# Modulated convolutions and a routed FFN on 8 cores: convolution weights loaded ahead of x, demodulation in two halves, corner blocks of R on a quarter array

## The chip, the cores and the metric

The kernel runs on the 8 NeuronCores of one Trainium2 chip, every core with 8 of the 64 batch rows. The metric is device microseconds of the slowest core. TensorE (PE) multiplies, and loads its weights on a track of its own (PEld); VectorE (DVE) and ScalarE (ACT) work on elements, GpSimd (POOL) does a few small things, SyncE (SP) issues the DMAs.

## What is computed

`x` is [64, 64, 1024], `cond_512` [64, 128]. Four modulated convolutions, each with weights of its own for every batch row, are followed by a dense layer with a routed low-rank part:

```python
def _layer(x, style, w, b, mw, mb, typ):          # 'same', 'upsample', 'same', 'downsample'
    s = style @ mw.T + mb
    weight = SCALE * w * s[:, None, :, None]
    demod = lax.rsqrt(jnp.sum(weight * weight, axis=(2, 3)) + EPS)
    weight = weight * demod[:, :, None, None]
    ...                                           # conv of length 3, with a blur where the length changes, + bias

logits = x_flat @ gate_w.T + expert_bias          # x_flat: output of the four layers, rows of 1024
one_hot = jax.nn.one_hot(jnp.argmax(logits, axis=-1), E)
base_out = jnp.einsum('bth,oh->bto', x, W_up)
z = jnp.einsum('nh,erh->ner', x_flat, lora_A)
delta = ...                                       # the chosen expert's z @ lora_B
return x + base_out + delta
```

## The kernel before

A core treats its 8 batch rows as 4 pairs (`PAIRS`); in a pair, row `a` (0 or 1) with its two halves of x, 64 channels each, fills 128 partitions. The layers are folded: layer 0 gives H (`first_h` for pair 0, `conv_h` for pair 1, `conv_h_middle` and `conv_h_outer` later), layers 1 to 3 with their blurs are multiplied into one set of taps R for each row (`first_q`, `first_r`, later `make_q`, `make_r`), and y is R applied to H (`first_y`, `conv_y`). y is transposed (`turn_y`) to YT, and `ffn(j, r, ...)` multiplies it with three column regions of the FFN weights; region 0 holds the gate and the low-rank A too. `route`, `turn_z` and `low_rank` add the chosen expert, `add` adds x and writes to OUT.

Pair 0 runs in float32. From pair 1 on every operand is split into a high part (written by ScalarE, `..._hi`, `split_x`, `h_split` and so on) and a low part (the difference, on VectorE), and three products replace one. The FFN weights are split likewise: `ffn_hi(r, half)` on ScalarE, `ffn_lo(r, c0)` on VectorE, 4 pieces for each region.

The start makes the scales. `modulate_x` gives s of layer 0 on TensorE, `modulate` those of all layers. The squared weights are summed over the taps (`square_w`, `sum_w`), `demod` multiplies the sums with the squared s, `variances`, `root` and `invert_root` make the demodulation `d_all` from it (a square root and one Newton step). From it come E3 (scale of T), E1, E2 and b0d. T0 (`first_t`) is the input of `first_q`, `first_q` that of `first_r`. The first H table is `h_tab` times s0 (`first_h_table`); V3 and V1 are blurred weights (`seed_v3`, `seed_v1` on ScalarE, `blur_...` on VectorE), from which t_const, r_tab and y_tab are filled. `edge_h`, `edge_u`, `edge_v` and `edge_y` compute the outermost columns apart. Dummy products (`keep_busy`) stand where TensorE would be idle at the start.

The order on each engine is written out by hand, one list of calls for each (lines 585 to 683 for ScalarE, 1008 to 1133 for VectorE, 1360 to 1464 for TensorE), and every engine does its list strictly in order; semaphores join them. SyncE issues the DMAs in the order of lines 318 to 349. On lines 332 to 337 it waits for two `ffn_lo(0, .)` before it loads the last half of region 2, for four before it loads lora_B, and then loads x of pair 2, which `x_differences(2, 0)` on VectorE waits for.

Of the kernel before, what the change touches and what calls it, by code (L numbers as in the profile page):

```python
# [20 lines left out]
def adaln_ffn_kernel(  # L21
# [65 lines left out]
    with ctx:  # L87
# [48 lines left out]
        with ExitStack() as early:  # L136
# [3 lines left out]
            w2_sum = early.enter_context(nc.sbuf_tensor("w2_sum", [P, L // 2, 2, C], F32))  # L140
# [46 lines left out]
        sP, dP = fB[0][:, 0:L * B], fB[0][:, L * B:2 * L * B]  # L187
# [14 lines left out]
        w_sq_ready, w2_sums, w2_ready = sem("w_sq_ready"), sem("w2_sums"), sem("w2_ready")  # L202
# [106 lines left out]
        def _(sp):  # L309
# [77 lines left out]
        def _(act):  # L387
# [220 lines left out]
            ffn_hi(0, 1)
            fill_y_table()
# [916 lines left out]
```

## Time and profile before

| | before |
|---|---|
| median of 3 runs | 113.61 us (112.78 to 115.59) |
| the profiled execution | 113.38 us |
| its span, slowest core (5) | 111.6 us |
| spans of the 8 cores | 110.2 to 111.6 us |
| TensorE busy | 106.7 us, 96% |
| VectorE, ScalarE busy | 81.3 and 60.6 us |
| granted clock | 1.000 (core 2: 0.997) |

The span goes from the first to the last instruction of a core; the execution's own time is 1.8 us longer. All times below count from the span's start. A float32 product appears as two records in the trace. A matmul's record is longer than its share of the engine, since records overlap; what one costs is read from start to start.

### The profile page before, as it was taken

The page shows a single profiled execution, that of the slowest core. Times are in us where ns is not written, and L with a number is a line of the kernel's source. Part 1 is how long each engine was busy: PE and PEld are TensorE (multiplying, and loading weights), DVE is VectorE, ACT ScalarE, POOL GpSimd, SP SyncE. Part 2 cuts the span into 40 slices and gives each one's busy share as a digit, 9 for nine tenths or more (in the row PEclk, how much of TensorE's full clock was granted, in tenths as well). Part 3 has the DMA queues.
Part 4 walks back from the last instruction along what each step waited for, and adds up shares of the span by engine and source line. Part 5 has one row for each costly group of instructions (what it writes and reads, how often), then busy time and mean ns, then how long its engine had stood idle before and what let it go on. Part 6 is the DMA issues. An engine that isn't in the chain of part 4 may idle for free.

```text
span 111.6 us, 1968 instructions; the slowest of 8 cores (110.2 to 111.6 us)
## 1 busy us (share of the span) xinstructions
PE 106.7 (96%) x715; PEld 101.9 (91%) x715; DVE 81.3 (73%) x190; ACT 60.6 (54%) x113; POOL 3.7 (3%) x26
## 2 busy tenths in 40 slices
PE   6997999999999999999999999999999999999990
PEld 6876789998998999999999999999999999999980
DVE  3138899979769999999999995998997803512301
ACT  5149897989699494689248635596526130200000
POOL 5001000002000000000000000000000000000000
PEclk9999999999999999999999999999999999999999
DMA  3799999978600000280047000000007500084021
GB/s 84 109 267 285 296 308 315 328 189 261 206 9 6 0 0 0 28 349 0 6 151 210 15 0 6 0 0 0 3 0 214 157 10 0 0 225 151 18 106 70
DMA packets 4185, 12.23 MB, mean 110 GB/s; under 512 B 432, under 2 KB 1072, under 8 KB 4176
## 3 DMA queue, kind: packets, MB, share of 16 engines
q1 hardware_dynamic: 4176, 12.10, 36.2%
q8 instruction: 6, 0.10, 0.4%
q14 instruction: 3, 0.02, 0.1%
HBM read 10.00 MB, written 2.10 MB: 108 GB/s over the span
## 4 chain that ended last, share of the span: by engine, by line
PE 86%; DMA 5%; DVE 4%; SPq 1%; issue 1%; DVEq 0%
PE f2B L1339 15%; PE f1B L1339 15%; PE f0B L1339 12%; PE yB L1312 8%; DMA wT<-conv_in 5%; PE qrB L1298 5%; PE tB L1325 3%; PE f1B L1236 3%; PE yB L1236 3%; PE qrB L1286 3%; PE h1B L1312 2%; PE h0B L1312 2%; PE h1B L1207 2%; PE h1B L1273 1%; PE h0B L1273 1%; PE h1B L1257 1%
## 5 line engine op out<-in xcount | busy, mean ns | idle before, releaser
L1339 PE MATMUL f2B<-WT,YT 128*128 128x384 f32 x96 | 18.3, 340 | 0.0
L1339 PE MATMUL f1B<-WT,YT 128*128 128x384 f32 x96 | 17.9, 338 | 0.0
L1339 PEld LDWEIGHTS f1B<-WT,YT 128*128 128x128 f32 x96 | 16.5, 188 | 0.1
L1339 PEld LDWEIGHTS f2B<-WT,YT 128*128 128x128 f32 x96 | 16.4, 188 | 0.1
L1339 PE MATMUL f0B<-WT,YT 128*128 128x292 f32 x96 | 14.0, 298 | 0.0
L1339 PEld LDWEIGHTS f0B<-WT,YT 128*128 128x128 f32 x96 | 13.1, 188 | 0.4 <-issue 0.2
L1312 PE MATMUL yB<-G,RR 128*128 128x256 f32 x72 | 9.6, 282 | 0.0
L1312 PEld LDWEIGHTS yB<-G,RR 128*128 128x128 f32 x72 | 9.0, 189 | 0.0
L491 ACT ACTIVATE YT<-tB 128x512 fp32r<-128x512 f32 x8 | 4.7, 592 | 7.6 <-PE tB L1325 7.6
L789 DVE SCALAR_TENSOR_TENSOR Y<-yB,d_all,mid 128x510 f32<-128x510 f32 x6 | 4.5, 749 | 5.2 <-PE yB L1312 5.2
L450 ACT ACTIVATE G<-H 128x771 fp32r<-128x771 f32 x6 | 5.1, 850 | 3.9 <-DVE H L753 3.9
L795 DVE TENSOR_TENSOR YT<-tB,YT 128x512 fp32r<-128x512 f32 x8 | 5.5, 685 | 2.4 <-ACT YT L491 2.4
L800 DVE TENSOR_TENSOR WT<-stage,WT 128x584 fp32r<-128x584 f32 (+1 forms) x8 | 6.6, 856 | 0.0
L1140 PE MATMUL f2B<-warm 128*128 128x128 f32 x22 | 5.4, 436 | 1.1 <-DVE warm L702 1.1
L496 ACT ACTIVATE zT<-tB 96x128 fp32r<-96x128 f32 x4 | 1.1, 272 | 9.7 <-PE tB L1346 9.5
L1298 PE MATMUL qrB<-Q,stat 128*128 128x256 f32 x45 | 6.1, 287 | 0.0
L1140 PEld LDWEIGHTS f2B<-warm 128*128 128x128 f32 x22 | 4.8, 329 | 1.1 <-DVE warm L702 1.1
L758 DVE TENSOR_TENSOR G<-H,G 128x771 fp32r<-128x771 f32 x6 | 5.7, 953 | 0.0
L782 DVE TENSOR_TENSOR RR<-R,RR 128x768 fp32r<-128x768 f32 x6 | 5.7, 951 | 0.0
L1298 PEld LDWEIGHTS qrB<-Q,stat 128*128 128x128 f32 x45 | 5.5, 189 | 0.1
L403 ACT ACTIVATE XS<-X,s 128x768 fp32r<-128x768 f32 x4 | 3.7, 929 | 3.2 <-DVE X L721 3.2
L501 ACT ACTIVATE WT<-stage 128x1168 fp32r<-128x1168 f32 (+1 forms) x4 | 5.3, 1331 | 0.0
(189 smaller groups left out, 200.7 us busy)
## 6 DMA issues: line engine op xcount, KB each, us to landing
rows<-x SPq DMA_DIRECT2D x4, 512.0 KB, 5.0
X<-x_pairs SPq DMA_DIRECT2D x3, 514.0 KB, 6.9
rows<-ffn_w SPq DMA_DIRECT2D x2, 768.0 KB, 13.9
stage<-ffn_w SPq DMA_DIRECT2D x2, 768.0 KB, 11.1
out<-rows SPq DMA_DIRECT2D x3, 512.0 KB, 3.7
stage<-ffn_w SPq DMA_DIRECT2D x2, 584.0 KB, 9.2
X<-x_first SPq DMA_DIRECT2D x2, 257.0 KB, 5.9
stage<-lora_b SPq DMA_DIRECT2D x1, 384.0 KB, 6.0
```

The costliest lines, as they stand in the source:

```text
L450: nc.scalar.activation(G[:, a, HI, :, 0:N + 1], h_planes(a), ACT.Copy).then_inc(h_hi, 1)
L491: nc.scalar.activation(YT[:, i % 2, HI, :, C * a:C * a + C], tB[:, :].rearrange("p (c o) -> p c o", o=C), ACT.Copy).then_inc(yt_hi, 1)
L501: nc.scalar.activation(ffn_part(HI, r, c0, c1), ffn_raw(r, c0, c1), ACT.Copy).then_inc(wt_hi, 1)
L758: nc.vector.tensor_tensor(G[:, a, LO, :, 0:N + 1], h_planes(a), G[:, a, HI, :, 0:N + 1].bitcast(F32), ALU.subtract).then_inc(h_lo, 1)
L782: nc.vector.tensor_tensor(RR[:, a, LO, :], R32[:, a, :], RR[:, a, HI, :].bitcast(F32), ALU.subtract).then_inc(r_lo, 1)
L795: nc.vector.tensor_tensor(yt[:, LO, :, :], tB[:, :].rearrange("p (c o) -> p c o", o=C), yt[:, HI, :, :].bitcast(F32), ALU.subtract).then_i ...
L800: nc.vector.tensor_tensor(ffn_part(LO, r, c0, c0 + 2), ffn_raw(r, c0, c0 + 2), ffn_part(HI, r, c0, c0 + 2).bitcast(F32), ALU.subtract).the ...
L1140: pe.matmul(bank[:, 0:P], warm[:], warm[:], start=True, stop=True)
L1236: mm = pe.matmul(y0B[a][:, N * f:N * f + N], R32[:, a, P * (3 - t):P * (4 - t)], h, start=(t == 0), stop=(t == 3))
L1298: mm = pe.matmul(dst[:, :, C * r:C * r + 2 * C], stat[:, w, R_TAB + t, :], Q[:, :, m, :].rearrange("p a (j f c) -> p f a j c", f=2, c=C)[: ...
L1312: mm = pe.matmul(dst, RR[:, a, w, P * taps[t]:P * taps[t] + P], G[:, a, m, g, t:t + N], start=(n == 0 and t == 0), stop=(n == 2 and t == 1))
L1339: mm = pe.matmul(fB[r][:, 0:n], YT[:, j % 2, w, c, :], WT[:, m, c, n0:n0 + n], start=(k == 0), stop=(k == FP - 1))
```

## The change

On SyncE wT (the convolution weights) is issued second, ahead of the H table and of the first half of x. The squares are divided anew by layers: ScalarE squares the weights of layers 0 and 2 on all 128 partitions at once and then those of layer 3, VectorE those of layer 1. Half 0 (layers 0 and 2) and half 1 (layers 1 and 3) each have their own sum, two products with 64 output columns (one for each half of the partitions, which takes the place of `copy_sums`), variance, root and inversion; half 1 goes to another bank. E3 is made after half 0, and E1, E2 after half 1. `modulate` stands ahead of all `first_h`, with 8 dummy products behind it where 6 stood ahead. In `first_r` the two corner blocks, of which only a 64 x 64 part is not zero, multiply that part alone. All three lists are written anew from the start to the end.

```diff
+    FULL, LOW, HIGH = slice(0, P), slice(0, C), slice(C, P)
+    R_PARTS = ((1, 0, 0, FULL, FULL), (2, 1, 1, FULL, FULL), (3, 0, 1, FULL, FULL), (0, 1, 0, LOW, HIGH), (4, 1, 2, HIGH, LOW))
...
             sp.dma_start(mod[:], mods).then_inc(l_mod, 16)
+            sp.dma_start(wT[:], conv_in).then_inc(l_conv_in, 16)
             sp.dma_start(h_tab32, conv_tabs[:, 0:2, :].rearrange("p t o -> p (t o)")).then_inc(l_h_tab, 16)
             sp.dma_start(x_cols(0, 0), x_first[0]).then_inc(x0_landed[0], 16)
-            sp.dma_start(wT[:], conv_in).then_inc(l_conv_in, 16)
...
-            def square_w():
+            def square_w(g):
                 act.wait_ge(l_conv_in, 16)
...
+                if g == 0:
+                    nc.scalar.activation(w_sq[:, 0:K, :], wT[:, 0:K, :], ACT.Square).then_inc(w_sq_ready, 1)
+                else:
+                    nc.scalar.activation(w_sq[C:P, K:2 * K, :], w3[C:P], ACT.Square).then_inc(w_sq_ready, 1)
...
+            def invert_root(g):
+                dve.wait_ge(var_ready, g + 1)
+                dve.wait_ge(root_ready, g + 1)
+                d, rt, v = (t[:, g::2, :] for t in (d_all, rt_tmp, var))
+                link(nc.vector.reciprocal(d, rt))
+                link(nc.vector.scalar_tensor_tensor(rt, d, -0.5, d, ALU.mult, ALU.mult))
+                link(nc.vector.tensor_tensor(rt, rt, v, ALU.mult))
+                nc.vector.scalar_tensor_tensor(d, rt, 1.5, d, ALU.add, ALU.mult).then_inc(d_ready, 1)
...
+            def demod(g):
                 pe.wait_ge(s_ready, 1)
...
+                pe.wait_ge(w2_ready, g + 1)
+                for e in range(2):
+                    mm = pe.matmul(dP[g][C * e:C * e + C, :], w2_sum[:, g, :], s_sq[:, g, :, :],
+                                   start=True, stop=True, skip_group_check=True)
                 mm.then_inc(d_psum, 1)
...
-                for t, (q, r) in enumerate(((1, 0), (0, 0), (1, 1), (0, 1), (1, 2))):
-                    mm = pe.matmul(qr_cols(0, a)[:, C * r:C * r + 2 * C], r_tab32[:, t, :],
-                                   Q0[:, a, :].rearrange("p (j f c) -> p f j c", f=2, c=C)[:, q],
-                                   start=(t == 0), stop=(t == 4), skip_group_check=True)
+                for t, q, r, rows, cols in R_PARTS:
+                    mm = pe.matmul(qr_cols(0, a)[cols, C * r:C * r + 2 * C], r_tab32[rows, t, cols],
+                                   Q0[rows, a, :].rearrange("p (j f c) -> p f j c", f=2, c=C)[:, q],
+                                   start=(t == 1), stop=(t in (3, 4, 0)), skip_group_check=True)
```

Three places of the lists follow. On TensorE, the start of the program from `modulate_x` to `first_r`; before (`h_tab` is the first H table, `T` T0, `Q` Q0, `w_sum` the summed squares):

```order
L1147 MATMUL f1B<-mod 64x8 x2
L1140 MATMUL f2B<-warm 128x128 x6
L1207 MATMUL h0B<-X,h_tab 128x256 x2
L1154 MATMUL f0B<-mod 64x8 x8
L1207 MATMUL h0B<-X,h_tab 128x256 x2
L1163 MATMUL f0B<-s_sq,w_sum 128x2x8 x2
L1207 MATMUL h1B<-X,h_tab 128x256 x4
L1171 MATMUL tB<-xs_edge,edge_in 128x80 x3
L1215 MATMUL qrB<-T,hq_tab 128x192 x2
L1215 MATMUL f0B<-T,hq_tab 128x192 x2
L1179 MATMUL tB<-h_edge,V1n 128x64 x3
L1223 MATMUL qrB<-Q,r_tab 128x128 x5
```

and now:

```order
L1162 MATMUL f1B<-mod 64x8 x2
L1168 MATMUL f0B<-mod 64x8 x8
L1155 MATMUL f2B<-warm 128x128 x8
L1177 MATMUL f0B<-s_sq,w_sum 64x16 x2
L1177 MATMUL f2B<-s_sq,w_sum 64x16 x2
L1221 MATMUL h0B<-X,h_tab 128x256 x4
L1221 MATMUL h1B<-X,h_tab 128x256 x2
L1229 MATMUL qrB<-T,hq_tab 128x192 x2
L1185 MATMUL tB<-xs_edge,edge_in 128x80 x3
L1229 MATMUL f0B<-T,hq_tab 128x192 x2
L1221 MATMUL h1B<-X,h_tab 128x256 x2
L1193 MATMUL tB<-h_edge,V1n 128x64 x3
```

`modulate`'s eight small products and the dummies have moved ahead of all `first_h`, the two halves of `demod` too, and the last `first_h` group behind both `first_q`.

On VectorE, from behind `r_odd_from_psum(0, 0)` to the fourth `ffn_lo` of region 0 (`WT<-stage`); before (`R<-f0B` are the odd taps of row 1, `TT` is `scale_t`, `v_edge` is `edge_v`, `stat<-r_tab` is `r_table_lo`, `stat<-hq_tab` is `q_table_lo`):

```order
L743 SCALAR_TENSOR_TENSOR TT<-t_const,E,TT 128x192
L800 TENSOR_TENSOR WT<-stage,WT 128x2x292
L863 TENSOR_TENSOR v_edge<-tB,E 128x48
L864 TENSOR_TENSOR v_edge<-tB,E 128x32
L868 TENSOR_TENSOR v_edge<-v_edge,v_bias 128x48
L869 TENSOR_TENSOR v_edge<-v_edge,v_bias 128x32
L800 TENSOR_TENSOR WT<-stage,WT 128x2x292
L1004 TENSOR_TENSOR stat<-r_tab,stat 128x640
L769 TENSOR_SCALAR R<-f0B,E 64x3x64
L770 TENSOR_SCALAR R<-f0B,E 64x3x64
L800 TENSOR_TENSOR WT<-stage,WT 128x2x292 x2
```

and now:

```order
L747 SCALAR_TENSOR_TENSOR TT<-t_const,E,TT 128x192 x2
L1011 TENSOR_TENSOR stat<-hq_tab,stat 128x256
L804 TENSOR_TENSOR WT<-stage,WT 128x2x292
L867 TENSOR_TENSOR v_edge<-tB,E 128x48
L868 TENSOR_TENSOR v_edge<-tB,E 128x32
L872 TENSOR_TENSOR v_edge<-v_edge,v_bias 128x48
L873 TENSOR_TENSOR v_edge<-v_edge,v_bias 128x32
L773 TENSOR_SCALAR R<-f0B,E 64x3x64
L774 TENSOR_SCALAR R<-f0B,E 64x3x64
L804 TENSOR_TENSOR WT<-stage,WT 128x2x292
L720 SCALAR_TENSOR_TENSOR XS<-X,s,XS 128x514
L804 TENSOR_TENSOR WT<-stage,WT 128x2x292 x2
```

Both `scale_t`, `q_table_lo` and the odd taps of row 1 now stand ahead of the second `ffn_lo`, and `split_x(1, 0)` (`XS`) ahead of the third; `r_table_lo` has gone behind.

On VectorE, a little later, from `q_split(1, 0)` (`Q`) to `yt_out(0, 1)`, the second `YT` row; before (`XS` is `split_x(1, 1)`):

```order
L748 SCALAR_TENSOR_TENSOR Q<-qrB,E,Q 128x256
L795 TENSOR_TENSOR YT<-tB,YT 128x8x64
L748 SCALAR_TENSOR_TENSOR Q<-qrB,E,Q 128x256
L716 SCALAR_TENSOR_TENSOR XS<-X,s,XS 128x514
L721 TENSOR_TENSOR X<-X 128x2x256
L800 TENSOR_TENSOR WT<-rows,WT 128x2x384
L795 TENSOR_TENSOR YT<-tB,YT 128x8x64
```

and now:

```order
L752 SCALAR_TENSOR_TENSOR Q<-qrB,E,Q 128x256 x2
L720 SCALAR_TENSOR_TENSOR XS<-X,s,XS 128x514
L799 TENSOR_TENSOR YT<-tB,YT 128x8x64
L804 TENSOR_TENSOR WT<-rows,WT 128x2x384
L725 TENSOR_TENSOR X<-X 128x2x256
L804 TENSOR_TENSOR WT<-rows,WT 128x2x384
L799 TENSOR_TENSOR YT<-tB,YT 128x8x64
```

`x_differences(2, 0)` (`X<-X`) still has one `ffn_lo` and `yt_out(0, 1)` behind it; the first FFN product on TensorE follows `yt_out(0, 1)` in both.

## Rows read from the trace of the kernel before

**Rows 1.** The page, its head and part 1: busy time, share of the span, instructions.

```profile
span 111.6 us, 1968 instructions; the slowest of 8 cores (110.2 to 111.6 us)
PE 106.7 (96%) x715; PEld 101.9 (91%) x715; DVE 81.3 (73%) x190; ACT 60.6 (54%) x113; POOL 3.7 (3%) x26
```

**Rows 2.** Chain that ended last, in order of time: start us, us, what.

```profile
2.11 5.98 DMA wT<-conv_in
...
32.37 1.43 PE h1B L1273 x12
33.80 1.07 PE f0B L1339 x6
...
38.11 2.40 PE f0B L1339 x18
...
108.50 0.19 PE f2B L1356
```

**Rows 3.** Timeline of VectorE: start us, us, engine line op out<-in xcount [idle before].

```profile
11.88 0.34 DVE L938 RECIPROCAL d_all<-rt_tmp 128x32 f32<-128x32 f32 x1
...
12.94 0.17 DVE L945 TENSOR_TENSOR E<-s,d_all 128x8 f32<-128x8 f32 x1
...
17.81 0.42 DVE L769 TENSOR_SCALAR R<-qrB,E 64x192 f32<-64x192 f32 x1
...
18.71 0.42 DVE L743 SCALAR_TENSOR_TENSOR TT<-t_const,E,TT 128x192 fp32r<-128x192 f32 x1
...
20.40 0.76 DVE L800 TENSOR_TENSOR WT<-stage,WT 128x584 fp32r<-128x584 f32 x1
...
22.82 1.44 DVE L800 TENSOR_TENSOR WT<-stage,WT 128x584 fp32r<-128x584 f32 x2
...
26.29 0.75 DVE L716 SCALAR_TENSOR_TENSOR XS<-X,s,XS 128x514 fp32r<-128x514 f32 x1
...
31.58 0.69 DVE L721 TENSOR_TENSOR X<-X 128x512 f32<-128x512 f32 x1 [1.63 <-DMA X<-x_pairs]
...
33.06 0.68 DVE L795 TENSOR_TENSOR YT<-tB,YT 128x512 fp32r<-128x512 f32 x1
```

**Rows 4.** Timeline of SyncE's queue: the issue of x for pair 2.

```profile
24.68 0.55 SPq L311 DMA_DIRECT2D X<-x_pairs  x1
```

**Rows 5.** Timeline of ScalarE at the start.

```profile
5.12 0.42 ACT L570 ACTIVATE stat<-hq_tab 128x256 fp32r<-128x256 f32 x1 [2.89 <-DMA hq_tab<-conv_tabs]
...
9.20 0.52 ACT L393 ACTIVATE V3R<-wT 128x384 f32<-128x384 f32 x1
```

**Rows 6.** Timeline of TensorE at the start (a count is of records, two per product).

```profile
3.90 2.93 PE L1140 MATMUL f2B<-warm 128*128 128x128 f32 x12
...
10.93 1.97 PE L1207 MATMUL h1B<-X,h_tab 128*128 128x256 f32 x8
12.83 0.89 PE L1171 MATMUL tB<-xs_edge,edge_in 64*128 64x80 f32 x6
13.80 0.89 PE L1215 MATMUL qrB<-T,hq_tab 128*128 128x192 f32 x4
14.52 0.81 PE L1215 MATMUL f0B<-T,hq_tab 128*128 128x192 f32 x4
15.45 0.88 PE L1179 MATMUL tB<-h_edge,V1n 64*128 64x64 f32 x6
16.26 1.38 PE L1223 MATMUL qrB<-Q,r_tab 128*128 128x128 f32 x10
17.48 1.28 PE L1223 MATMUL f0B<-Q,r_tab 128*128 128x128 f32 x10
18.59 0.79 PE L1188 MATMUL tB<-u_edge,v_tab 128*128 128x72 f32 x6
19.22 1.94 PE L1236 MATMUL yB<-H,R 128*128 128x256 f32 x8
```

**Rows 7.** Timeline of VectorE on core 4: its wait for x.

```profile
29.83 0.70 DVE L721 TENSOR_TENSOR X<-X 128x512 f32<-128x512 f32 x1 [0.24 <-DMA X<-x_pairs]
```

More of the change, by code:

```diff
@@ L1017, in _ @@
             scale_s23()
-            variances()
+            square_w()
+            sum_w(0)
             blur_v3()
-            invert_root()
-            scales_e3()
+            sum_w(1)
+            blur_v1()
+            variances(0)
+            h_sum_table()
+            invert_root(0)
+            scales_e3()
+            variances(1)
+            first_t()
+            invert_root(1)
+            h_sum_table_lo()
+            blur_v1n()
             scales_e1_e2()
-            first_t()
+            edge_biases()
@@ L1024, in _ @@
             edge_h_scale()
-            blur_v1n()
-            q_table_lo()
+            h_table_lo()
             first_q()
-            scale_t(1, 0)
-            edge_biases()
             edge_u()
             r_odd_from_psum(0, 0)
+            scale_t(1, 0)
             scale_t(1, 1)
+            q_table_lo()
             ffn_lo(0, 0)
             edge_v()
+            r_odd_from_psum(0, 1)
             ffn_lo(0, 2)
-            r_table_lo()
-            r_odd_from_psum(0, 1)
+            split_x(1, 0)
@@ L1038, in _ @@
             ffn_lo(0, 4)
             ffn_lo(0, 6)
+            r_table_lo()
             edge_y()
             ffn_lo(1, 0)
-            split_x(1, 0)
             ffn_lo(1, 2)
             q_split(1, 0)
-            yt_out(0, 0)
             q_split(1, 1)
             split_x(1, 1)
+            yt_out(0, 0)
+            ffn_lo(1, 4)
             x_differences(2, 0)
-            ffn_lo(1, 4)
+            ffn_lo(1, 6)
             yt_out(0, 1)
+            r_odd_from_psum(1, 0)
             ffn_lo(2, 0)
+            r_sums(1, 0)
@@ L1052, in _ @@
             ffn_lo(2, 2)
-            ffn_lo(2, 4)
-            r_odd_from_psum(1, 0)
-            x_differences(2, 1)
+            r_odd_from_psum(1, 1)
+            r_sums(1, 1)
             scale_t(2, 0)
             h_differences(1, 0)
-            r_sums(1, 0)
-            r_odd_from_psum(1, 1)
+            x_differences(2, 1)
+            scale_t(2, 1)
             h_differences(1, 1)
-            r_sums(1, 1)
+            r_split(1, 0)
             h_split(1, 0)
-            r_split(1, 0)
@@ L1093, in _ @@
+            x_differences(3, 0)
+            r_odd_from_psum(2, 0)
+            h_differences(2, 0)
+            h_from_psum(2, 1)
+            x_differences(3, 1)
+            r_sums(2, 0)
+            r_odd_from_psum(2, 1)
+            r_split(2, 0)
+            h_split(2, 0)
+            split_x(3, 0)
+            scale_t(3, 0)
+            h_differences(2, 1)
+            scale_t(3, 1)
+            y_from_psum(2, 0)
             r_sums(2, 1)
-            q_split(3, 0)
-            h_differences(2, 1)
@@ L1360, in _ @@
             modulate_x()
+            modulate()
+            demod(0)
+            demod(1)
             first_h(0, 0)
-            modulate()
             first_h(0, 1)
-            demod()
             first_h(1, 0)
+            first_q(0)
+            edge_h()
+            first_q(1)
             first_h(1, 1)
-            edge_h()
-            first_q(0)
-            first_q(1)
             edge_u()
@@ L1388, in _ @@
             ffn(0, 2, 8, 12)
+            ffn(0, 1, 0, 6)
+            ffn(0, 1, 6, 12)
+            make_q(2)
+            ffn(0, 1, 12, 18)
+            conv_y(1, 0)
             ffn(0, 2, 12, 14)
```

263 lines of the change are left out of this document (117 added, 146 removed).

## Prediction, made before the changed kernel ran

> **What bounds the kernel now.** I read the page first: TensorE is busy for 106.7 of 111.6 us [rows 1]. So time can only come out of three things: matmul work removed, stretches in which matmuls run slower than elsewhere, and the late start. Next I read the chain of waits in order of time. After the weights of the convolution have landed (issued third, 2.11 + 5.98 = 8.09 us), it is nearly all matmul [rows 2]. In the FFN stage it is dense: 18 products with 292 columns take 2.40 us, 0.133 each. Only the first six at 33.80 take 1.07 instead of 0.80 us. That is a stall of 0.27 us where the FFN begins [rows 2]. From there to 108.69 us the change adds and removes no matmul; only order differs. So the question is when the FFN can begin, and whether the new order then leaves gaps.
>
> Two things must be there for that beginning. On TensorE `conv_h(1,1)` ends at 32.37 + 1.43 = 33.80 [rows 2]. On VectorE the low part of the transposed y, `yt_out(0,1)`, ends at 33.06 + 0.68 = 33.74, and it stands behind `x_differences(2,0)`, which waited 1.63 us for x of pair 2, until 31.58 [rows 3]. That DMA was issued at 24.68 [rows 4], since SyncE's queue holds it behind waits for two and for four `ffn_lo(0,.)`, which ended at 21.16 and 24.26 [rows 3]. So two paths end within 0.1 us of each other, **the matmul path and the path of x**, and a gain on one alone is not passed on.
>
> **The start, on the matmul path.** The queue brought the H table by 5.12 us [rows 5] with 266 KB issued (138 of `mod`, 128), and wT by 8.09 with 811 KB (x_first's 257 and wT's 288 more; sizes by the shapes in the code). wT now stands at 426 KB, so between these it lands at 5.12 + 2.97 x 160/545 = 6.0; I take 6.2 (bounds 5.1, and 6.9 for twice that delay). The first half of x takes wT's old place, 8.1.
>
> Before the first H table ScalarE now does square, seed V3, square, seed V1, table. A seed is 0.52 us [rows 5]; the table, with two thirds of a seed's columns, is taken at 0.5, the squares with half at 0.4 each. 6.2 + 0.4 + 0.52 + 0.4 + 0.52 + 0.5 = 8.55. So `first_h` waits for this table until 8.55, with x there, and this is what the earlier weights cost. The eight dummy products behind `modulate` lie under that wait: 12 records took 2.93 us, 0.24 each, at 3.90 [rows 6] (the first 128-column records of `first_r` are at 0.12), so 16 take at most 3.9 us from about 4.7. They end by 8.6, and before it if the rate rises as it did.
>
> From 8.55 three of the four `first_h` groups run: 12 records at 1.90/8 (10.93 to 12.83 [rows 6]) make 2.85, to 11.4. Then `first_q(0)` needs T0. Its chain: `variances(0)` stands behind both blurs and the second sum and is done by about 9.2; a root 0.25; the four steps of `invert_root` 1.06 (11.88 to 12.94 [rows 3]; half the columns, but each waits for the one before, so I take it whole and pay it twice); E3 and T0 0.6, with ScalarE's second root between: 11.45. So T0 is just in time, and the second half of the demodulation (1.06 us more) lies under matmuls: E1 and E2 at about 13.4 against `edge_u` at 14.8. If that cover goes, it costs what it is late, one to one.
>
> The rest up to `first_r`: `first_q` 0.72 twice (13.80 to 14.52 [rows 6]), `edge_h` 0.97 (12.83 to 13.80), one `first_h` 0.95, `edge_u` 0.81 (15.45 to 16.26) [rows 6]: 4.2 us, so `first_r(0)` starts at 15.6 where it stood at 16.26: **-0.65** (bounds: -1.2 without any wait, 0 if T0 is 0.65 later).
>
> **The quarter blocks.** Before, ten records of `first_r` take 16.26 to 17.48, then 17.48 to 18.59: 1.22 and 1.11 [rows 6]. Now six records stay (0.67) and four become 64 x 64. Alone in turn these stream as long as before (0.44); side by side, half (0.22). The trace has no quarter block. The nearest rows are six records on half the array: 0.97 for `edge_h` and 0.81 for `edge_u`, against 0.63 for the six of `edge_v` on the whole array (18.59 to 19.22 [rows 6]). Going to a part of the array and back costs 0.2 to 0.3 us in a row like that. So one `first_r` takes 0.67 + 0.33 (between turn and side by side) + 0.25 = 1.25, against 1.17: **+0.15** for both (bounds -0.45: side by side, nothing for the change; +0.6: in turn, 0.3 for the change).
>
> On this the Trainium skill, TensorEngine Tiling (Array Packing), "Key Properties", says that a change of tiling mode drains the array, and "Gotcha 1: PSUM Pressure" that different row tiles cannot access the same PSUM bank at one time. Here both quarter blocks write one bank from different row halves. By that rule the blocks run in turn and the change costs twice per `first_r`, which is the upper bound; the half-array rows agree with the drain, and no run here shows the bank.
>
> So the matmul path is 0.5 earlier. `edge_v` to the end of `conv_h(1,1)` is the same work: 33.80 - 18.59 = 15.2, from 18.1 to **33.3**.
>
> **The path of x.** On VectorE the first two `ffn_lo` ended 3.35 us after `r_odd_from_psum(0,0)` began (17.81 to 21.16 [rows 3]). Now one more `scale_t` (0.42), `q_table_lo` (as large, 0.42) and `r_odd_from_psum(0,1)` (twice 0.42) stand ahead of the second: 5.0. `first_r(0)` ends at about 17.0, so the second `ffn_lo` ends at 22.0, **0.9 later** than 21.16. Then `split_x(1,0)` 0.75 and two `ffn_lo` 1.44 [rows 3]: the fourth ends at 24.2, 0.1 earlier than 24.26. SyncE's queue is thus let go for the last FFN weights 0.9 later and for x of pair 2 0.1 earlier. If the issue decides, x lands at 31.5; if the bytes ahead of it decide, up to 0.9 later, 32.4. I take 31.7. Behind it VectorE does as much as before (one difference, one `ffn_lo`, `yt_out(0,1)`): 31.58 to 33.74 is 2.16. So the FFN can begin at **33.85**, and the 33.3 of TensorE become a wait of half a microsecond.
>
> **The sum.** Before, the FFN's start with its stall counts as 33.80 + 0.27 = 34.07. Now it is 33.85: -0.2. In the FFN stage I walked VectorE and ScalarE from 33.7 on through pair 1: the tightest places are `conv_y(1,0)`, whose low parts are done about 1 us before TensorE comes to it (8.5 us of VectorE's pieces against 9.5 of products ahead of it), and the FFN's third weights, also about 1 us; so 0 for the new order, with 0 to 0.5 us as its bound. Nothing is removed behind. The profiled execution took 113.38 us (its span 111.6 and 1.8 around it), 0.2 under the median of 113.61: 113.38 - 0.2 = 113.2, and with the cores on which x is early, **113.1**.
>
> **The rivals.** *x is not last.* On core 4 VectorE went on with x at 29.83 after a wait of just 0.24 [rows 7]. If all cores see that, the FFN begins when TensorE comes, 33.3 or earlier: 34.07 - 33.3 = 0.8 gained, 112.6; with `first_r` at its good bound and wT at 5.5, 111.8. Against it: the slowest core counts, and that was one with late x.
>
> *x is later (slower).* The place is `x_differences(2,0)`; it decides from the moment x lands after 31.9, where 31.9 + 2.16 passes the old 34.07. At 32.4 the FFN begins at 34.55, 0.5 later, 113.9; with 0.5 of gaps in the new order 114.4. For it: the FFN weights ahead of x are let go 0.9 later. Against: x's own issue is no later.
>
> *The quarter blocks run in turn with a drain at each change.* Then TensorE comes at 33.75, still under the 33.85 of x: 113.1 all the same, and the rival above, x not last, is worth only 0.3. This is the case that the rules of the Trainium skill's TensorEngine Tiling (Array Packing) named above describe. *Side by side without a price*: 32.85, hidden likewise under x.
>
> *A large gap in the new order*: one buffer of pairs 2 or 3 late by over 2.3 us, 115.9 or more; each pair's chain repeats with some 1 us to spare, so little speaks for it.
>
> **How the numbers follow.** x holds the start, 112.8 to 113.6: 0.52. x not last, 111.8 to 112.8: 0.25. x later, 113.6 to 114.4: 0.15. Large gap: 0.05. All bounds at their best (wT at 5.1, 0.45 from the blocks, x early, no gaps), under 111.3: 0.03. Within these the blocks run in turn at the full price in 4 of 10 and side by side without one in 1 of 10; under x neither moves the end. Leaving out about one in ten at each end gives 112.0 to 114.2. About 2% (2.3 us) is what a measurement of this kernel tells from no change: faster 0.04, same 0.9, slower 0.06.
>
> **What would show it.** Right: `first_h` beginning near 8.5 behind the first H table; `first_r(0)` at 15.3 to 15.9; 1.1 to 1.4 us for each `first_r`; the second `ffn_lo` after 21.5; a wait of TensorE ahead of the first FFN product that ends with `yt_out(0,1)`, behind a wait for x. Wrong: x landing before 31 on the slowest core, a first `first_r` later than 16.3, or a gap of TensorE of over 0.5 us behind 40 us.

## The result, and the profile after

The changed kernel is slower by 1%: 114.21 us (median of 12 runs, 113.72 to 115.68) against 113.11 us (112.78 to 116.37) of the kernel before beside it, ratio 1.0093 [1.0073, 1.0114]. The forecast was 113.1 in a range of 112.0 to 114.2. Ratios here and below compare undisturbed executions alone, so one can differ from the quotient of two medians, most of all in `hold_dve`, where only four of ten count. The profiled execution took 114.29 us.

| core | 0 | 1 | 2 | 3 | 4 | 5 | 6 | 7 |
|---|---|---|---|---|---|---|---|---|
| `first_r(0)` starts, before | 16.04 | 16.20 | 16.24 | 16.16 | 15.91 | 16.26 | 16.00 | 15.23 |
| after | 16.70 | 16.07 | 16.15 | 15.71 | 16.01 | 15.14 | 16.33 | 16.29 |
| from there to the FFN's first product, before | 17.39 | 17.48 | 17.39 | 17.38 | 17.37 | 17.54 | 17.48 | 17.38 |
| after | 18.13 | 18.13 | 18.13 | 18.13 | 18.13 | 18.13 | 18.13 | 18.13 |

Each entry is a start, or a difference of two starts, in TensorE's timeline of that core. The page of after, its head and part 1, answers to [rows 1]:

```profile
span 112.5 us, 1998 instructions; the slowest of 8 cores (110.9 to 112.5 us)
PE 108.2 (96%) x723; PEld 103.5 (92%) x723; DVE 82.3 (73%) x196; ACT 61.1 (54%) x114; POOL 3.7 (3%) x26
```

The chain that ended last, in order of time (start us, us, what), answers to [rows 2]:

```profile
0.74 2.97 DMA mod<-mods
...
4.15 0.85 PE f0B L1168 x16
5.00 3.71 PE f2B L1155 x16
8.71 0.33 PE f0B L1177 x4
9.04 0.21 PE f2B L1177 x4
9.26 2.66 PE h0B L1221 x8
...
29.98 1.48 ACT WT L507
31.46 0.58 ACT H L435
32.04 0.68 ACT Y L479
...
32.76 0.66 PE tB L1339 x4
33.42 1.43 PE h1B L1287 x12
34.84 3.49 PE f0B L1353 x24
```

Before, the chain began with the landing of wT. Now it begins with the landing of `mod`, the load issued first, and goes over `modulate` (L1168) and 16 dummy records of 3.71 us (L1155), so the earlier wT bounds nothing any more. Then it goes over ScalarE at 29.98: `ffn_hi(1,1)` (L507), `h_from_psum(1,0)` and only then `y_first(1)` (L479), for whose result `turn_y(0,1)` waits. From the FFN's first product to the end of the span it is 77.6 to 77.9 us over the cores, and was 77.5 to 77.8: nothing was lost behind.

ScalarE and VectorE on core 0, timelines (start us, us, engine, line, operation [idle before <- releaser]):

```profile
4.87 0.36 ACT L521 ACTIVATE w_sq<-wT 128x192 f32<-128x192 f32 x1 [2.64 <-DMA wT<-conv_in]
...
6.49 0.49 ACT L528 ACTIVATE h_tab<-hq_tab,s 128x256 f32<-128x256 f32 x1
...
11.01 0.44 ACT L555 ACTIVATE T<-t_const,E 128x192 f32<-128x192 f32 x1
```
```profile
9.09 0.17 DVE L922 TENSOR_SCALAR var<-f0B 128x16 f32<-128x16 f32 x1 [1.06 <-PE f0B L1177]
...
31.49 0.96 DVE L804 TENSOR_TENSOR WT<-rows,WT 128x768 fp32r<-128x768 f32 x1 [0.52 <-ACT WT L507]
32.38 0.69 DVE L725 TENSOR_TENSOR X<-X 128x512 f32<-128x512 f32 x1
```

wT was there by 4.87 and the first H table was done at 6.98, 1.6 us ahead of the forecast 8.55. VectorE waited 1.06 us for the first demodulation product. At 32.38 `x_differences(2,0)` no longer waits for x, where before it waited 1.63 us [rows 3]: VectorE itself comes later, behind ScalarE.

TensorE at the start on core 0, the slowest, and on core 5, the fastest, as in [rows 6]:

```profile
3.99 1.01 PE L1168 MATMUL f0B<-mod 128*64 128x8 f32 x16
4.93 3.78 PE L1155 MATMUL f2B<-warm 128*128 128x128 f32 x16
8.64 0.40 PE L1177 MATMUL f0B<-s_sq,w_sum 128*64 128x16 f32 x4
...
9.19 2.73 PE L1221 MATMUL h0B<-X,h_tab 128*128 128x256 f32 x8
...
12.62 0.81 PE L1229 MATMUL qrB<-T,hq_tab 128*128 128x192 f32 x4
...
16.70 1.30 PE L1237 MATMUL qrB<-Q,r_tab 128*128 128x128 f32 x10
17.93 1.30 PE L1237 MATMUL f0B<-Q,r_tab 128*128 128x128 f32 x10
19.16 0.89 PE L1202 MATMUL tB<-u_edge,v_tab 128*128 128x72 f32 x6
```
```profile
4.67 3.35 PE L1155 MATMUL f2B<-warm 128*128 128x128 f32 x16
...
8.30 1.99 PE L1221 MATMUL h0B<-X,h_tab 128*128 128x256 f32 x8
...
15.14 1.30 PE L1237 MATMUL qrB<-Q,r_tab 128*128 128x128 f32 x10
```

On core 0 all 16 dummies are slow, 3.71/16 = 0.23 each with the first and last taken in, and the rate rises only inside `first_h`: eight records in 2.73 in place of 1.99 us. On core 5 alone it rises within the dummies. Slow and full rate are told apart here by the starts of equal records: 0.21 against 0.11 us apart for 128 columns, 0.43 against 0.22 for 256.

### The profile page after: what moved, and what is told of

Read it like the earlier page. It is cut to its first block, busy times and chain, and to the rows that moved or that the text cites. A ratio compares the mean times of both kernels' runs of the same rounds, so it can differ in the third digit from the quotient of the medians.

```text
span 112.5 us, 1998 instructions; the slowest of 8 cores (110.9 to 112.5 us)
## 1 busy us (share of the span) xinstructions
PE 108.2 (96%) x723; PEld 103.5 (92%) x723; DVE 82.3 (73%) x196; ACT 61.1 (54%) x114; POOL 3.7 (3%) x26
## 4 chain that ended last, share of the span: by engine, by line
PE 91%; ACT 3%; DMA 3%; DVE 0%; issue 0%; ACTq 0%
PE f1B L1353 15%; PE f2B L1353 15%; PE f0B L1353 12%; PE yB L1326 8%; PE tB L1339 3%; PE f2B L1155 3%; PE yB L1250 3%; PE qrB L1312 3%; PE f1B L1250 3%; PE qrB L1300 3%; DMA mod<-mods 3%; PE h0B L1221 2%; PE h1B L1326 2%; PE h0B L1326 2%; PE h1B L1221 2%; ACT WT L507 1%
## 5 line engine op out<-in xcount | busy, mean ns | idle before, releaser
L1155 PE MATMUL f2B<-warm 128*128 128x128 f32 x26 | 6.3, 433 | 1.1 <-DVE warm L706 1.1
L1155 PEld LDWEIGHTS f2B<-warm 128*128 128x128 f32 x26 | 5.7, 330 | 1.1 <-DVE warm L706 1.1
L466 ACT ACTIVATE R<-qrB,E 64x256 f32<-64x256 f32 x7 | 3.2, 460 | 5.8 <-PE qrB L1312 3.4
L486 ACT ACTIVATE mid<-h0B,y_fix,d_all 128x512 f32<-128x512 f32 x3 | 2.3, 780 | 6.3 <-PE h0B L1326 6.3
L473 ACT ACTIVATE RR<-R 128x768 fp32r<-128x768 f32 x6 | 4.9, 840 | 0.9 <-DVE R L781 0.8
```

Of the source, the lines that this page charges most:

```text
L473: nc.scalar.activation(RR[:, a, HI, :], R32[:, a, :], ACT.Copy).then_inc(r_hi, 1)
L1155: pe.matmul(bank[:, 0:P], warm[:], warm[:], start=True, stop=True)
```

## The experiments

Three theories stood at the outset. **A**, the start: `modulate`'s 16 small records now stand ahead of the dummies, TensorE stays at its slow rate longer, and the earlier data lie unused behind the dummies. **B**, the quarter blocks cost more than forecast. **C**, the new order behind `first_r`, around `turn_y(0,1)` and x. "After" and "before" name the two kernels.

### Quarter blocks

`full_r` is after with `first_r` on the whole array:

```diff
-for t, q, r, rows, cols in R_PARTS:
-    mm = pe.matmul(qr_cols(0, a)[cols, C * r:C * r + 2 * C], r_tab32[rows, t, cols], Q0[rows, a, :]...[:, q], ...)
+for t, (q, r) in enumerate(((1, 0), (0, 0), (1, 1), (0, 1), (1, 2))):
+    mm = pe.matmul(qr_cols(0, a)[:, C * r:C * r + 2 * C], r_tab32[:, t, :], Q0[:, a, :]...[:, q], ...)
```

> The changed kernel with first_r on the whole array again, all else kept. Theory A (the start: eight dummy products ahead of demod and a matmul rate that rises late): the quarter blocks are worth little, first_r goes from 1.23 us back to 1.1 to 1.2, and the time stays within 0.2 us of the changed kernel, about 114.1. Theory B (the quarter blocks run in turn and each change of the array's shape costs): first_r goes below 1.1, edge_v behind it from 0.73 to 0.63, and most of the loss of 1 us is back, about 113.3.

Measured 114.23 us, ratio 1.0086 [1.0054, 1.0119], where after has 1.0093. On TensorE the blocks do cost: from `first_r(0)` to the FFN it is 17.90 in place of 18.13 on the cores that wait for nothing else. But VectorE on three cores now waits 0.4 to 1.0 us for x, and the time stays. B falls as the whole cause. How the blocks run is in after's timeline of TensorE on core 0, cut to 17.7 to 17.8 us, and in its groups of lines by form from 17.3 on (busy us, mean ns of one, idle):

```profile
17.57 0.44 PE L1237 MATMUL qrB<-Q,r_tab 64*64 64x128 f32 x4
```
```profile
L1237 PE MATMUL qrB<-Q,r_tab 64*64 64x128 f32 x4 | 0.4, 294 | 0.0
```

Four quarter records lie within 0.44 us at 0.294 each, so the last begins some 0.15 behind the first. In turn, at the 0.111 of whole records, it would be 0.33. In the single records they start in pairs, 7 ns apart: the two blocks run side by side. What they save is paid for the change of array: 1.23 in all, against 1.22 and 1.11 [rows 6], and `edge_v` behind them takes 0.73 to the next product against 0.63.

### The order behind first_r

Three repairs of order: `y_ahead` is after with Y, `b_x2` is before with X, `y_x2` is after with Y and X, `y_x2_full` is `y_x2` with whole-array `first_r`.

```diff
 # Y, ScalarE                        # Y, VectorE
 yt_out(0, 0)                        +x_differences(2, 0)
+y_first(1)                           ffn_lo(1, 4)
 ffn_hi(1, 1)                        -x_differences(2, 0)
 h_from_psum(1, 0)                   +yt_out(0, 1)
-y_first(1)                           ffn_lo(1, 6)
 yt_out(0, 1)                        -yt_out(0, 1)
 # X, SyncE
+sp.wait_ge(h_psum, upto(0, 1))
+load_x(2)
 sp.wait_ge(wt_lo[0], 2)
 load_ffn(2, 1)
 sp.wait_ge(wt_lo[0], 4)
 sp.dma_start(lb_raw, lora_b3).then_inc(l_lora, 16)
-sp.wait_ge(h_psum, upto(0, 1))
-load_x(2)
```

> The changed kernel with ScalarE's y_first(1) ahead of ffn_hi(1, 1) and h_from_psum(1, 0), and VectorE's yt_out(0, 1) ahead of ffn_lo(1, 6), as before the change. Theory C (the new order there holds turn_y(0, 1) and with it the FFN's start): the wait of TensorE ahead of turn_y(0, 1) goes, the FFN begins 0.4 to 0.6 us earlier, about 113.7. Theory A: the same gap is only a consequence of a late start, since ScalarE catches up; at most 0.2 us, 114.0.

Measured 114.08, ratio 1.0075 [1.005, 1.0099]. The wait of `turn_y(0,1)` is gone, and the path of x stands behind it: from `first_r(0)` to the FFN it is 17.73 to 18.43 over the cores. So the order is as theory C has it, but the time is nearer to what A expected. VectorE and TensorE on core 4:

```profile
32.14 0.69 DVE L725 TENSOR_TENSOR X<-X 128x512 f32<-128x512 f32 x1 [1.47 <-DMA X<-x_pairs]
```
```profile
34.36 1.88 PE L1353 MATMUL f0B<-WT,YT 128*128 128x292 f32 x12 [0.20 <-DVE YT L799]
```

> The kernel before with the early issue of x of pair 2 alone. As two paths end within 0.1 us there, the stall of 0.27 us at the FFN's start goes and no more: 112.9. If x was not last on the slowest cores: no change, 113.2.

Measured 113.12, ratio 1.001 [0.999, 1.0031]: before, an earlier x gains nothing that shows. From `first_r(0)` to the FFN it is 17.37 to 17.39, where before has 17.37 to 17.54: x held the FFN by less than 0.2 us on any core.

> The kernel y_ahead, and SyncE issues x of pair 2 ahead of the last FFN half and of lora_B, so that it waits for no ffn_lo. Theory of the path of x: VectorE no longer waits in x_differences(2, 0) (0.8 to 1.9 us in y_ahead), the FFN begins as conv_h(1, 1) ends, 0.4 to 0.7 us earlier than in y_ahead on the slow cores, about 113.4. If x isn't what holds the start, 114.1 as y_ahead.

Measured 113.92, ratio 1.0076 [1.005, 1.0102]. No core waits for x, and from `first_r(0)` to the FFN it is 17.76. But the slowest core's `first_r(0)` was at 16.77 in the profiled execution, and of the 0.37 us of the trace (18.13 - 17.76) the time shows 0.2.

> The changed kernel with the three repairs behind first_r only: whole-array blocks, y_first(1) and yt_out(0,1) ahead, x pair 2 issued early. The start is as changed. Theory A: first_r(0) keeps its spread of 15.1 to 16.7 over the cores, from there to the FFN 17.5 in place of 18.13, so the spans are 110.4 to 112.0, the time 113.5 to 113.9, ratio 1.003 to 1.007: about half of the loss comes back. Rival (the start costs nothing): ratio 1.000 or below.

Measured 113.48, ratio 1.0016 [0.9985, 1.0046], from `first_r(0)` to the FFN 17.51 to 17.53. TensorE on core 7, the slowest:

```profile
16.45 1.38 PE L1237 MATMUL qrB<-Q,r_tab 128*128 128x128 f32 x10
...
33.97 3.48 PE L1353 MATMUL f0B<-WT,YT 128*128 128x292 f32 x24
```

The ratio lies between the two expectations: the repairs together give back 0.77 of the 0.93 points of per cent, 0.87 us, where whole-array blocks alone, Y alone and Y with X gave back 0.18 points at most. After Y alone and after whole-array blocks alone, x holds the FFN on some cores and hides part of the gain. By the profiles it is 18.13 - 17.52 = 0.61 us, 0.37 from the order and 0.24 from the blocks; the rest lies within the intervals. So theories B and C each had a share, and most of the loss against before arose behind `first_r(0)`. The start, which should have gained 0.65, stood still: in the table above the mean over the cores is 16.00 before and 16.05 after.

### The start

`b_modulate_ahead` puts on before only what after does to TensorE's start: `modulate` directly behind the first style product, then the six dummy calls.

```diff
 mm.then_inc(s0_psum, 1)
-keep_busy(6)
 ...
 modulate_x()
-first_h(0, 0)
 modulate()                  # now ends in keep_busy(6)
+first_h(0, 0)
```

> The kernel before with one edit: modulate's eight small products stand directly behind those of s0, and the six dummies and both first_h groups of row 0 behind them. Theory A: the small products keep the matmul rate from rising, it rises 1 to 3 us later than at 5.5 to 7.5, first_h runs at 0.43 us per record in part, and the time grows by 0.3 to 1.0 us, about 113.7. If the rate rises after a time that doesn't depend on what runs: no change or 0.1 less, 113.1.

Measured 113.19, ratio 0.9991 [0.9963, 1.0018], the time of the second expectation. TensorE on core 0, and the demodulation on core 0 of before:

```profile
4.66 2.93 PE L1140 MATMUL f2B<-warm 128*128 128x128 f32 x12
7.38 3.28 PE L1207 MATMUL h0B<-X,h_tab 128*128 128x256 f32 x8
10.50 0.51 PE L1163 MATMUL f0B<-s_sq,w_sum 128*128 128x16 f32 x4
```
```profile
10.24 0.62 PE L1163 MATMUL f0B<-s_sq,w_sum 128*128 128x16 f32 x4 [0.80 <-DVE s_sq L899]
```

The reason of that expectation, a rise that does not depend on what runs, is not what the traces show. By the spacing of equal records the rate rose between 4.7 and 7.9 us over the cores of before, and between 8.2 and 10.3 here, though the dummies begin only 0.8 us later; in after it is 7.4 to 10.9. So this part of theory A is shown, and its price is not: all twelve dummies are slow, and `first_h` takes 3.28 in place of 2.2, but the demodulation waits for wT's sums anyway (on core 0 of before until 10.24, with 0.80 us idle). The slow records cost next to nothing there. **In the kernel before, the wait for wT is the cover of the slow start.**

`dummies4` is after with four dummy calls behind `modulate`:

```diff
-keep_busy(8)
+keep_busy(4)
```

> The changed kernel with 4 dummy products behind modulate in place of 8. Theory A: demod begins at about 6.9 us in place of 8.6 and first_h at about 7.2 to 8, but the rate rises no earlier, so that first_h takes up to 0.43 us per record; first_r begins 0.4 to 1.0 us earlier, about 113.5. If the dummies are what raises the rate, it rises later still and nothing is gained or up to 0.5 lost. Theory B, theory C (order around turn_y(0, 1)): no change, 114.2.

Measured 115.54, ratio 1.0193 [1.0142, 1.0244]. Fewer dummies let TensorE begin earlier and make it later, by more than the 0.5 us expected at worst. The rate rises at 10.5 to 14.1 over the cores. Core 0:

```profile
6.67 0.40 PE L1177 MATMUL f0B<-s_sq,w_sum 128*64 128x16 f32 x4
7.69 0.41 PE L1177 MATMUL f2B<-s_sq,w_sum 128*64 128x16 f32 x4 [0.62 <-DVE w_sum L918]
8.54 3.66 PE L1221 MATMUL h0B<-X,h_tab 128*128 128x256 f32 x8 [0.44 <-DMA X<-x_first]
```

The first demodulation could run at 6.67, but then TensorE waits for sums and for x, and `first_h` runs all at the slow rate: 3.66.

`wt_back` is after with wT issued at its old place, `b_wt_ahead` is before with wT issued directly behind `mod`.

```diff
 sp.dma_start(mod[:], mods).then_inc(l_mod, 16)
+sp.dma_start(wT[:], conv_in).then_inc(l_conv_in, 16)      # b_wt_ahead; wt_back the reverse
 sp.dma_start(h_tab32, ...)
 sp.dma_start(x_cols(0, 0), x_first[0]).then_inc(x0_landed[0], 16)
-sp.dma_start(wT[:], conv_in).then_inc(l_conv_in, 16)
```

> The changed kernel with wT issued at its old place, behind h_tab and x_first(0); all else as changed. Theory A (the lead of wT is used up by the dummies at half rate): wT lands at 9.0 to 9.5 and the demodulation, which now stands ahead of first_h, starts at 9.7 to 10.4 in place of 8.0 to 9.0, so first_r(0) starts 1.0 to 1.7 later, at 16.5 to 17.5, spans 112.8 to 113.6, ratio 1.016 to 1.023. Rival (the lead is worth nothing, x hides it): the ratio stays at 1.009.

Measured 117.22, ratio 1.0367 [1.0315, 1.0419], worse than expected. The waits come while TensorE is still slow. On four cores the rate then rises only at 13 to 14.2, on three by 9.9. That the waits put it off is likely but not shown: one of the four late cores waited just 0.2 us, and one of the three early ones 0.5. Core 3, with a granted clock of 0.57 between 11 and 15 us, starts `first_r(0)` at 19.14.

```profile
9.38 0.29 PE L1177 MATMUL f0B<-s_sq,w_sum 128*64 128x16 f32 x4 [1.11 <-DVE w_sum L918]
10.46 0.29 PE L1177 MATMUL f2B<-s_sq,w_sum 128*64 128x16 f32 x4 [0.78 <-DVE w_sum L918]
```

> The kernel before with one edit: wT issued directly behind mod, as the change does it; order on the engines as before. Theory A: the wait for s_sq and w_sum ahead of the undivided demodulation (0.33 to 1.31 us, starts 9.43 to 10.46) goes, the demodulation starts at 8.6 to 9.3, first_r(0) at 15.0 to 15.6, but x pair 2 is still issued at the same point and lands near 31.5, so the FFN starts 0 to 0.6 earlier: time 112.5 to 113.1, ratio 0.995 to 1.000. Rival (x_first now comes late): TensorE waits 0.5 us or more for x_first ahead of first_h, and the ratio is 1.003 or more.

Measured 116.6, ratio 1.0295 [1.0271, 1.0319]: the rival's case. With wT ahead, the first half of x comes late, TensorE waits 0.6 to 1.7 us for x or its table ahead of `first_h` on seven cores, and on two of them the granted clock then fell to 0.50 (core 2: 10 to 16 us). TensorE on core 2, and the same core over a stretch (us, then busy time and count of PE, PEld, DVE, ACT, POOL, granted clock, DMA share, GB/s):

```profile
8.33 1.10 PE L1207 MATMUL h0B<-X,h_tab 128*128 128x256 f32 x4 [1.72 <-DMA X<-x_first]
```
```profile
9.00:16.00 7.00, 7.00 (x34) 5.60 (x33) 3.70 (x18) 4.08 (x11) 0.38 (x1) 0.54 0.98 307
```

On the other six cores `first_r(0)` starts at 15.2 to 16.3, as before: wT's lead is paid for by x. In after x lands under the dummies; with half of them (`dummies4`) core 0 waits for it. In the other executions too one core or more ended at 114.4 or later; some of these have a mean granted clock of 1.00, and what made them late is not shown.

The remaining seven try to have both, the early data and the full rate. `rate_first` is after with D6/0, V and `first_h(0,0)` ahead of both demodulations; `combo` is `rate_first` with Y, X and whole-array `first_r`; `hold` is after with D6/6; `hold_all` adds Y, X, whole array; `hold_dve` is after with D6/4 and V; `hold_dve_all`, `hold16_all` (D8/2) and `hold20_all` (D10/1) add Y, X and whole array to it.

```diff
 # Dm/n: dummy calls (two records each) behind the first style product / behind modulate
 mm.then_inc(s0_psum, 1)
+keep_busy(m)
 ...
 mm.then_inc(s_psum, 1)
-keep_busy(8)
+keep_busy(n)
 # V, VectorE
+square_w(); sum_w(0); blur_v3(); sum_w(1)
 sum_s(); square_s(); scale_s23()
-square_w(); sum_w(0); blur_v3(); sum_w(1)
 blur_v1()
```

> The changed kernel with six dummies directly behind s0, modulate's small products behind them and no dummies after; first_h(0, 0) stands ahead of the two halves of demod, and VectorE does the s scales behind the sums of the squared weights. Theory A (the matmul rate): the rate rises at 5.5 to 7.5 us as before the change, all first_h groups take 0.22 us per record, first_r begins at 15.3 to 15.8 on every core in place of 15.1 to 16.7, and 0.6 to 0.9 us come back on the slowest core, about 113.5. Rival (the path of x and the order ahead of turn_y(0, 1) hold the FFN's start): first_r earlier, the FFN's start not, 114.1.

Measured 115.25, ratio 1.0154 [1.009, 1.0218]. In the profiled execution (113.68 us) all cores lay within 111.4 to 111.9, the rate up before `first_h`; in the other three one or two cores ended at 113 or later.

> rate_first, y_ahead, the early issue of x and first_r on the whole array together. If the three causes (late rate, order ahead of turn_y(0, 1), path of x) are what cost the time, first_r begins at 15.5 and the FFN at about 32.9 on every core, 0.9 us ahead of the kernel before: 112.3. If a gap behind 34 us is also at work, 113 or more.

Measured 115.06, ratio 1.0173 [1.0144, 1.0201]. The profiled execution, at 116.66 the longest of the six, shows one such core: seven have 111.0 to 111.7, core 5 has 114.8. TensorE there, and over a stretch:

```profile
9.26 2.04 PE L1221 MATMUL h0B<-X,h_tab 128*128 128x256 f32 x4 [2.60 <-DMA X<-x_first]
```
```profile
9.00:15.00 6.00, 5.74 (x20) 4.28 (x21) 2.82 (x15) 2.65 (x9) 0.38 (x1) 0.50 1.00 304
```

TensorE waited 2.60 us for the first half of x, and the clock was granted at half (1.2 of 2.4 GHz) for the next six. This does not explain the ratio: the late cores of the other five executions ended at 112.7 to 113.5 with mean granted clocks of 0.98 to 1.00, and what made them late is not shown.

> The changed kernel with one edit: 6 of its dummy calls (12 records) stand behind the first style product, ahead of modulate, and 6 (12 records) behind modulate. Theory A (the half-rate start is what cost the time): the rate rises within the first 12 records, by 6.5 to 7.5 on every core, modulate takes 0.64 in place of 1.01, the 12 records behind it take some 1.4 and cover the landing of x until about 8.7, so no core falls idle for long; first_r(0) then starts at 15.2 to 15.8 on all cores (15.1 to 16.7 in the changed kernel's profile), and with the 18.13 from there to the FFN and 77.7 behind it the spans are 111.0 to 111.6, the time 113.1 to 113.5, ratio near 1.002. Rival (the rate is not it, x or the scales are): first_r(0) stays spread over 15.1 to 16.7 and the ratio stays at 1.009.

Measured 115.27, ratio 1.0182 [1.0119, 1.0245]. This does not test theory A: `modulate` came later, and VectorE's squares and sums of the weights queue behind its result, so the second demodulation waited on every core. Core 0:

```profile
10.04 0.29 PE L1178 MATMUL f2B<-s_sq,w_sum 128*64 128x16 f32 x4 [0.64 <-DVE w_sum L918]
```

> The changed kernel with the dummies as in hold, first_r on the whole array, y_first(1) and yt_out(0,1) ahead of the second ffn parts of step 1, and x pair 2 issued ahead of the last FFN half and lora. Theory A: first_r(0) starts at 15.2 to 15.8 on all cores, from there to the FFN 17.5 (17.53 in the kernel that had the other three edits and whole-array first_r), spans 110.4 to 111.0, time 112.4 to 112.9, ratio 0.995 to 0.999: a little faster than before. Rival (a late x, or a core that falls to the half clock after an idle gap, sets the time): one core late by 1 us or more, ratio above 1.005.

Measured 115.38, ratio 1.0184 [1.0076, 1.0292]: the same wait on seven cores. Core 3 does not wait; its rate rose only at 11.4, and it was the latest.

> The changed kernel with 12 dummy records behind the first style product, 8 behind modulate, and VectorE's sums of the squared weights ahead of its work on the modulate result (that order kept the second demodulation half waiting 0.65 in the run hold). Theory A (the half-rate start is what makes the slowest core late): modulate ends at 6.6 to 7.5, the dummies behind it take 1.1, the demodulation starts at 7.8 to 8.7, first_h at 8.2 to 9.1 and at full rate, first_r(0) 6.84 behind that as on core 5 of the changed kernel, at 15.0 to 15.9; plus 18.13 and 77.7 the spans are 110.9 to 111.8, the time 112.9 to 113.6, ratio 1.000 to 1.004. Rival C (x_first, now behind wT, lands later than the dummies end, and a core that idles falls to half rate): some core's first_r(0) is at 16.5 or later, ratio 1.010 or more.

Measured 116.0, ratio 1.0107 [1.0034, 1.0181]. V mends the wait. Seven cores start `first_r(0)` at 14.60 to 15.82, one at 17.45. In nine of the ten executions one or two cores ended at 113.2 or later; the tenth took 113.53.

> As hold_dve, with whole-array first_r, y_first(1) and yt_out(0,1) ahead, and x pair 2 issued ahead of the last FFN half. Theory A: first_r(0) at 15.0 to 15.9, the FFN 17.5 later, spans 110.3 to 111.1, time 112.3 to 112.9, ratio 0.994 to 0.999. Rival C: as in hold_dve, ratio 1.005 or more.

Measured 115.8, ratio 1.0204 [1.0142, 1.0267]. Seven cores have spans of 110.3 to 111.1, where before's eight have 110.2 to 111.6, and core 0 has 113.8. Core 0 and core 4:

```profile
4.28 2.93 PE L1155 MATMUL f2B<-warm 128*128 128x128 f32 x12
7.14 1.03 PE L1169 MATMUL f0B<-mod 128*64 128x8 f32 x16
...
10.65 3.07 PE L1222 MATMUL h0B<-X,h_tab 128*128 128x256 f32 x8
```
```profile
3.81 2.15 PE L1155 MATMUL f2B<-warm 128*128 128x128 f32 x12
5.89 0.64 PE L1169 MATMUL f0B<-mod 128*64 128x8 f32 x16
...
14.98 1.38 PE L1238 MATMUL qrB<-Q,r_tab 128*128 128x128 f32 x10
```

Core 0 never idles here. Its twelve dummies were all slow when `modulate` began, and then the rate did not rise until well into `first_h`. The rival's late x is not needed for this core.

> hold_dve_all with 16 dummy records ahead of modulate and 4 behind it. Theory A (the rate rises within a dense row and is put off when the row ends in small records first): a row of 16 slow records lasts 3.7, to 7.5; the rate rises within it on all or nearly all cores, modulate takes 0.64, first_r(0) starts at 14.9 to 15.9, no core above 111.3, time 112.4 to 113.1, ratio 0.994 to 1.000. Rival (late cores come from something else, such as a late x_first or mod): one core still ends at 113 or later, ratio above 1.010.

Measured 115.76, ratio 1.017 [1.009, 1.0249]. The time is the rival's, the cause again the rate: on three cores all 16 records are slow, and there `first_r(0)` starts at 18.2 to 18.9, with no wait for x. Core 1:

```profile
4.20 3.78 PE L1155 MATMUL f2B<-warm 128*128 128x128 f32 x16
```

> The same with 20 records ahead of modulate and 2 behind it. Theory A: the last slow records are covered with some 0.5 to spare, first_r(0) at 15.2 to 16.3, no core above 111.7, time 112.7 to 113.4, ratio 0.996 to 1.002. Rival: one core still ends at 113 or later, ratio above 1.010.

Measured 114.33, ratio 1.0074 [1.0045, 1.0102]. In the profiled execution the rate rises within the dense row on all cores, `modulate` takes 0.64 on all, and none is late; the last rise is on core 4, after most of the row:

```profile
3.86 4.41 PE L1155 MATMUL f2B<-warm 128*128 128x128 f32 x20
8.20 0.64 PE L1169 MATMUL f0B<-mod 128*64 128x8 f32 x16
```

But then `first_r(0)` starts at 15.9 to 17.0, no earlier than before, and in two other executions a late core remains (ended at 114.1 and 115.9). So neither expectation is met. What theory A says of the rate fits the profiled cores, but the time it promised did not come: the longer row costs what it brings. No version of the changed kernel beat the kernel before; the nearest, `y_x2_full`, is level with it.

## Why the prediction was wrong

**The sign.** The forecast was level, 113.1; measured was 1.0093, slower, within the 2% of "same" but with an interval that excludes level, and the median lies 0.01 above the upper end of the range. The rival on the slower side, x later (113.9 to 114.4), names the time but not the cause: nothing in after waits for x on core 0.

**The step that failed: "The eight dummy products behind `modulate` lie under that wait ... They end by 8.6, and before it if the rate rises as it did."** There was no such wait: the table was done at 6.98, so the dummies set the start themselves. Their end at 8.64 is the forecast's; what failed is the overlap, the rate, and the price of what comes behind them. The rate did not rise as it did: with the small records ahead of the dummies, which `b_modulate_ahead` tests alone, it rises later, and the prediction priced `first_h` at the full rate. On core 0 the sum of the prediction then runs so: the dummies end 0.1 later than the table was forecast; both demodulation halves, eight records, stood in no term, +0.55 (8.64 to 9.19; on core 5, at the full rate, 0.34); the 12 `first_h` records take 9.19 to 12.62 = 3.43 against 2.85, +0.58; the rest to `first_r(0)` 4.08 against 4.2, -0.12. Together 15.6 + 1.1 = 16.70, the measured start, beyond the 16.3 that the prediction named as a sign of being wrong. The -0.65 came out as +0.44, against the slowest core before. `b_modulate_ahead` shows the same slow records on the old kernel at no cost, since the wait for wT covers them.

The Trainium skill, TensorE: Matmul & The Clock Gate, "What's actually happening", says that the slower of the two clocks is the default and that activity releases it. The spacing of equal records agrees (0.21 us for 128 columns, later 0.11); the granted clock in the profile reads 1.00 in that stretch, so the spacing decides.

**wT at 6.2 (5.1 to 6.9)**: wrong, it was there at 4.0 to 5.4 over the cores. The trace of before gave no landing at its new place, and the estimate from the bytes in line was 0.8 to 2.2 us too late. The table's 8.55 fell with it.

**T0 at 11.45, in time, and the second half under matmuls**: right in the number, by luck. On core 0 T0 was done at 11.01 + 0.44 = 11.45. But `variances(0)` did not stand behind the blurs, which ended at 8.04; it waited 1.06 us for the demodulation product behind the dummies, and ended at 9.26 where 9.2 was forecast. `first_q(0)` came at 12.62 and did not wait.

**The quarter blocks at 1.25, +0.15 for both**: the sum was right, 1.23 each. Its terms were not: the blocks run side by side, not "between", and the changes cost more, so that the two errors cancel by luck. Some bounds do not follow from the prediction's own figures: side by side without a price, 0.67 + 0.22 gives -0.56 for both and not -0.45; in turn, 0.67 + 0.44 + 0.3 gives +0.48 and not +0.6; and 0.15 + 0.45 below 33.3 is 32.7, not 32.85. None of them moved the forecast. By the rule of the Trainium skill, TensorEngine Tiling (Array Packing), "Gotcha 1: PSUM Pressure", as the prediction read it, the two blocks on one bank would run in turn; their starts within some 0.15 us say otherwise, and the measurement decides. The drain of "Key Properties" agrees: 0.73 against 0.63 for `edge_v` behind a quarter group.

**"`edge_v` to the end of `conv_h(1,1)` is the same work: ... 15.2"**: the second step that failed. On core 0 it is 19.16 to 34.83, 15.67. TensorE's matmuls are the same; 0.1 of the difference is the `edge_v` behind a quarter group. For the rest, `turn_y(0,1)` waits for `y_first(1)` behind 1.48 us of `ffn_hi(1,1)` on ScalarE, and goes with Y (17.73 in place of 18.13 on core 0 of `y_ahead`). I had costed the new order there on VectorE alone. With the late start it made TensorE's path the later one: it came at 34.83, where 33.3 was forecast and x was to hold the FFN until 33.85. Of these 1.5 us 1.1 are the start's and 0.5 this step's.

**The path of x, FFN at 33.85**: not seen in after, where VectorE came to x after it had landed. `y_ahead` shows it as soon as ScalarE's order is mended, with waits for x that end at 30.8 to 32.1 over the cores (forecast 31.7). The fourth `ffn_lo` ended at 25.4 and not at 24.2, since all starts were later.

**0 for the rest**: right, 77.7 us from the FFN's start to the end on the slowest core, 77.8 before. The sum with the measured FFN start and its stall (3.49 - 24 x 0.133 = 0.30), 35.13 in place of 34.07, gives 113.38 + 1.06 = 114.4, against 114.29.

## What to carry to other kernels

A wait at the start of a kernel is also the cover under which TensorE comes to its full rate; who takes the wait away has to ask what rate the work behind it will have, on the slowest of all cores. In these runs the rise came later where `modulate` stood ahead of the dummies, and on some cores the clock fell to half behind a wait shortly after the rise. Where two paths end within some tenths of each other, a repair of one can show almost nothing: here one or two repairs gave back 0.18 points of per cent at most, and all three together 0.77.

## What the runs showed of the hardware that was not expected

- The page's granted clock of 1.00 does not say that records run at full rate: at the start of after, dummies of 128 columns are spaced 0.21 us at 1.00; records of as many columns are 0.11 apart later. A fall in mid-run is shown: 0.50 behind the gap of 2.60 us in `combo`.
- Gaps of 1.25 and 1.72 us ahead of `first_h` in `b_wt_ahead` were followed by a half clock on their cores; one of 1.59 us on its core 5, and one of 1.31 us on core 1 of `combo`, were not.
- The rise differs between cores of one execution: in `hold20_all`, with the same program on each, the 20 records took 3.12 to 4.41 us.
- Two quarter blocks in opposite corners of the array ran side by side into one PSUM bank, their records 7 ns apart, and the change to them and back took what that saved.
